# Extra units of an expert mixture: fixed experts and weights in SBUF, only the slot of rows looked up

**Profile.** One profiled execution on the slowest core, in us unless ns is written; L12 is line 12 of the kernel. 1 busy time (PEld: TensorE's weight loads), 2 busy tenths in 40 slices (PEclk: granted clock), 3 DMA queues, 4 the chain that ended last, 5 costly groups with the idle time before them and its releaser, 6 DMA issues.

```text
span 374.2 us, 9639 instructions
## 1 busy us (share of the span) xinstructions
PE 334.8 (89%) x2568; PEld 300.5 (80%) x2568; DVE 255.6 (68%) x998; ACT 194.5 (52%) x548; POOL 213.9 (57%) x235
## 2 busy tenths in 40 slices
PE   5899799999999999898799999999988899999910
PEld 3568678888888989787689999999877799999800
DVE  5988986989898999665556766566533236666640
ACT  2125366556464646564346777777544456556500
POOL 2011146576767676755564788787677702767780
PEclk9999999999999999999999999999999999999965
DMA  5949985121221111112789999996545546554110
GB/s 146 301 128 314 323 240 187 56 93 56 85 84 60 62 60 62 60 62 74 211 254 287 299 305 301 286 288 173 162 139 168 165 123 153 177 172 127 37 36 7
DMA packets 47366, 59.14 MB, mean 158 GB/s; under 512 B 6042, under 2 KB 35188, under 8 KB 47316
## 3 DMA queue, kind: packets, MB, share of 16 engines
q1 hardware_dynamic: 40532, 41.53, 38.5%
q0 software_dynamic: 6416, 16.88, 12.8%
q10 hardware_dynamic: 368, 0.13, 0.1%
HBM read 36.95 MB, written 21.56 MB: 156 GB/s over the span
## 4 chain that ended last, share of the span: by engine, by line
PE 62%; DVE 14%; issue 8%; POOL 5%; DVEq 4%; ACT 4%; DMA 1%; POOLq 0%; ACTq 0%
PE bank L681 13%; PE bank L657 12%; PE bank L571 7%; PE bank L558 5%; PE bank L572 3%; PE bank L503 3%; PE bank L488 3%; PE bank L504 3%; PE bank L489 3%; PE bank L528 3%; DVEq L349 2%; POOL rstdb L769 2%; POOL out_dram L773 2%; DVE pay L1333 2%; PE bank L515 1%
## 5 line engine op out<-in xcount | busy, mean ns | idle before, releaser
L882 ACT ACTIVATE hid<-bank,wb 128x128 f32<-128x128 f32 x312 | 89.0, 368 | 47.7 <-PE bank L657 44.0
L657 PE MATMUL bank<-x1T,wb 128*128 128x128 f32 (+1 forms) x624 | 83.9, 277 | 4.7 <-issue 4.3
L681 PE MATMUL bank<-w2all,hid 128*128 x624 | 85.2, 279 | 1.9 <-DVE pay L1333 0.8
L753 POOL DMA_INDIRECT slot_rows<-pay,sidx x64 | 67.8, 1059 | 32.1 <-issue 16.2
L657 PEld LDWEIGHTS bank<-x1T,wb 128*128 128x128 f32 x624 | 75.8, 192 | 7.5 <-issue 7.5
L681 PEld LDWEIGHTS bank<-w2all,hid 128*128 128x128 f32 x624 | 75.8, 192 | 5.9 <-issue 5.3
L773 POOL DMA_INDIRECT out_dram<-pay x64 | 63.5, 992 | 19.3 <-issue 13.0
L1327 DVE SCALAR_TENSOR_TENSOR pay<-bank,pay 128x128 f32<-128x128 f32 (+1 forms) x78 | 27.2, 348 | 42.6 <-PE bank L681 41.0
L744 POOL TENSOR_TENSOR rstd<-ve,half 128x4 f32<-128x4 f32 x16 | 17.6, 1098 | 62.3 <-DVE nm L999 62.3
L571 PE MATMUL bank<-s,hsb 128*128 128x128 f32 x256 | 41.1, 283 | 2.9 <-ACT hsb L835 2.3
L1333 DVE SCALAR_TENSOR_TENSOR pay<-bank,pay 128x128 f32<-128x128 f32 (+1 forms) x78 | 26.5, 339 | 19.5 <-issue 14.4
(11 more groups left out here) (200 smaller groups left out, 550.5 us busy)
## 6 DMA issues: line engine op xcount, KB each, us to landing
wb<-pair_weights SPq DMA_DIRECT2D x64, 258.0 KB
pay<-slot_rows SPq DMA_DIRECT2D x37, 136.0 KB
xg<-in_L_attn_u_dram SPq DMA_DIRECT2D x16, 256.0 KB, 4.0
wb<-expert_weights SPq DMA_DIRECT2D x28, 129.0 KB
pair_weights<-wall SPq DMA_DIRECT2D x2, 903.0 KB, 8.7
pair_weights<-wall SPq DMA_DIRECT2D x2, 774.0 KB, 10.4
pair_weights<-wall SPq DMA_DIRECT2D x2, 645.0 KB, 9.0
pair_weights<-wall SPq DMA_DIRECT2D x2, 516.0 KB, 7.8
```

The source lines that it names most:

```text
L657: last = mm(ps_h[v][k][:, b * P:(b + 1) * P], wb[m % DW][:, k, b * P:(b + 1) * P], columns[k], start=True, stop=True)
L681: last = mm(ps_y[v][:, k * P:(k + 1) * P], hid[v][:, k, b, :], w, start=b == 0, stop=b == HB - 1)
L753: pool.indirect_dma_start(rows_d, bass.IndirectOffsetOnAxis(ap=sidx[:, t:t + 1], axis=0), row(t).bitcast(I32), None).then_inc(scattered if ...
L882: last = act.activation(hid[v][:, k, b, :], ps_h[v][k][:, b * P:(b + 1) * P], ACT.Gelu, bias=wb[m % DW][:, k, HID + b:HID + b + 1])
```

**Old kernel.**

- time, median of 3: 376.06 us
- profiled execution: its time, its span: 376.03 us, 374.2 us
- TensorE matmul busy (share of span): 334.8 us (89%)
- TensorE weight load: 300.5 us (80%)
- VectorE: 255.6 us (68%)
- ScalarE: 194.5 us (52%)
- GpSimd: 213.9 us (57%)
- DMA, mean rate over the span: 158 GB/s
- chain that ended last: PE, DVE, issue, POOL: 62%, 14%, 8%, 5%

**Task.**

```python
T, D, H, E, TOP_K = 32 * 256, 128, 256, 8, 2         # all in float32
# first layer: a linear recurrence over each sequence (circulant state map), then a norm
x = layernorm(x + attn(x))
# second layer: a shared expert and the best 2 of 8 routed experts for each row, then a norm
probs = softmax(x @ router_w + router_b)
weights = probs where it is one of the row's two largest, else 0
shared = gelu(x @ sw1 + sb1) @ sw2 + sb2
expert_out[e] = gelu(x @ rw1[e] + rb1[e]) @ rw2[e] + rb2[e]
x = layernorm(x + shared + sum over e of weights[:, e] * expert_out[e])
```

**Patch.** There is one extra unit for each of the 27 steps between neighbouring bins (and a 28th, empty one). Its expert is the one that joins at that step, known when the kernel is built, so the table of experts goes, with its copy of the weights in DRAM and the 28 fetches of weights. The extra turns read first-layer weights and biases from `wall`, which holds all experts in SBUF, and the second-layer weights at fixed addresses. What is still computed on the chip is the slot of left rows in which the step lies (or an empty slot, 27), and the two slots of a turn are packed into one word. TensorE and VectorE load one word a turn for both units, ahead of the second layer and between the two multiply-adds. The eight weight buffers `wb` are counted by slots and no longer by turns.

```diff
@@ -42,6 +42,18 @@
 
 PAIRS = pair_order()
 NB = len(PAIRS)
+
+
+def joining():
+
+    steps = []
+    for i, (one, two) in enumerate(zip(PAIRS, PAIRS[1:])):
+        expert, = set(two) - set(one)
+        steps.append((expert, max((b for b in range(i + 1) if expert in PAIRS[b]), default=-1)))
+    return steps
+
+
+JOINS = joining()
 BLK = P
 ROWS = NB * T
 FIRST = NP - 2
...
+SLOTS = 32
...
-SLOTS_TURN, EXTRAS_TURN, TABLE_TURN = 1, 4, 7
+SLOTS_TURN = 1
...
-    member = np.array([[float(e in pair) for e in range(E)] for pair in PAIRS])
-    step = np.zeros((P, 3 + 2 * E + NB))
+    step = np.zeros((P, 3 + NB + 2 * NX))
     step[:NB, 0] = start
     step[:NB, 1] = 1 - words
     step[:NB, 2] = np.diff(words, prepend=0)
-    step[:NB, 3:3 + E] = member
-    step[:NB, 3 + E:3 + 2 * E] = -np.diff(member, axis=0, prepend=0)
-    step[:NB, 3 + 2 * E:] = np.eye(NB) - np.eye(NB, k=1)
+    step[:NB, 3:3 + NB] = np.eye(NB) - np.eye(NB, k=1)
+    for x, (_, last) in enumerate(JOINS):
+        step[x + 1, 3 + NB + x] = 1
+        step[last + 1, 3 + NB + NX + x] = 1
...
-    experts_d = nc.dram_tensor("expert_weights", (E, P, WROW), F32).ap()
...
         def word(eng, n):
             return eng.value_load(btab[0:1, n:n + 1], min_val=0, max_val=(ROWS - BLK) * E * E + E * E - 1)
 
-        def extra_word(eng, m, k):
+        def extra_word(eng, m):
+
+            x = m - FULL
+            return eng.value_load(xtab[0:1, x:x + 1], min_val=0, max_val=REST * SLOTS + REST)
+
+        def extra_slots(eng, m):
+            w = extra_word(eng, m)
+            return [nc.s_assert_within(eng.snap(a), 0, REST, skip_runtime_bounds_check_because=
+                                       "the word is made of two slots of left rows") for a in (w >> 5, w & (SLOTS - 1))]
+
+        def extra_expert(m, k):
 
             x = 2 * (m - FULL) + k
-            return eng.value_load(xtab[0:1, x:x + 1], min_val=0, max_val=REST * E)
-
-        def extra_slot(eng, w):
-            return eng.snap((w >> 3) + FULL, min_val=FULL, max_val=NT)
-
-        def extra_expert(eng, w):
-            return eng.snap(w & (E - 1), min_val=0, max_val=E - 1)
+            return JOINS[x][0] if x < len(JOINS) else 0
 
         def extras(m):
 
@@ -366,10 +380,6 @@
         def slot(m):
 
             return m if m < FULL else m - NXB if m >= FULL + NXB else None
-
-        def wb_landed(m):
-
-            return 16 * sum(2 if extras(i) else 1 for i in range(m % DW, m + 1, DW))
 
...
-                elif a == E - 1:
-                    sp.dma_start(experts_d.rearrange("e p c -> p e c"), wall[:, :, :]).then_inc(pair_in, 16)
-
-            def fetch_weights(m, at):
-                reused(sp, h_sb, 2 * (m - DW + 1))
-                sp.dma_start(wb[m % DW][:, :, :], pairs_d[bass.ds(at & (E * E - 1), 1)]
-                             .rearrange("o p k c -> (o p) k c")).then_inc(wb_in[m % DW], 16)
-
-            def fetch_extras(m):
-                reused(sp, h_sb, 2 * (m - DW + 1))
-                for k in range(2):
-                    expert = extra_expert(sp, extra_word(sp, m, k))
-                    sp.dma_start(wb[m % DW][:, k, :], experts_d[bass.ds(expert, 1)]
-                                 .rearrange("o p c -> (o p) c")).then_inc(wb_in[m % DW], 16)
+
+            def fetch_weights(n, at):
+                if n >= DW:
+                    sp.wait_ge(h_sb, 2 * (turn_of(n - DW) + 1))
+                sp.dma_start(wb[n % DW][:, :, :], pairs_d[bass.ds(at & (E * E - 1), 1)]
+                             .rearrange("o p k c -> (o p) k c")).then_inc(wb_in[n % DW], 16)
 
             def fetch_rows(n, at):
                 sp.dma_start(row(n).bitcast(I32), rows_d[bass.ds(at >> 6, BLK), :]).then_inc(xs_in[n % DW], 16)
 
             sp.wait_ge(table, 1)
-            sp.wait_ge(pair_in, (2 * (E - 1) + 1) * 16)
+            sp.wait_ge(pair_in, 2 * (E - 1) * 16)
             for n in range(4):
                 fetch_weights(n, word(sp, n))
             sp.wait_ge(scattered, FIRST * PT * 16)
-            for m in range(MB):
-                if m == EARLY:
+            for n in range(NT):
+                if n == EARLY:
                     sp.wait_ge(table, 2)
                     sp.wait_ge(scattered_last, (NT - FIRST * PT) * 16)
-                if m == FULL:
+                if n == FULL:
                     sp.wait_ge(table, 3)
-                if extras(m):
-                    fetch_extras(m)
-                    continue
-                at = word(sp, slot(m))
-                if m >= 4:
-                    fetch_weights(m, at)
-                if m < FULL:
-                    fetch_rows(m, at)
+                at = word(sp, n)
+                if n >= 4:
+                    fetch_weights(n, at)
+                if n < FULL:
+                    fetch_rows(n, at)
...
             def first_layer(m, columns):
                 v = m % 2
-                pe.wait_ge(wb_in[m % DW], wb_landed(m))
+                n = slot(m)
+                if n is not None:
+                    pe.wait_ge(wb_in[n % DW], n // DW * 16 + 16)
                 pe.wait_ge(xt_sb, min(m + 1, FULL))
                 reused(pe, h_sb, 2 * (m - 1))
                 for k in range(2):
+                    w = wall[:, extra_expert(m, k), :] if n is None else wb[n % DW][:, k, :]
                     for b in range(HB):
-                        last = mm(ps_h[v][k][:, b * P:(b + 1) * P], wb[m % DW][:, k, b * P:(b + 1) * P], columns[k], start=True, stop=True)
+                        last = mm(ps_h[v][k][:, b * P:(b + 1) * P], w[:, b * P:(b + 1) * P], columns[k], start=True, stop=True)
                     last.then_inc(h_ps, 1)
 
             def second_layer(m, experts):
@@ -665,33 +667,27 @@
                 more = ps_y[v][:, 2 * P:4 * P]
                 if m == SLOTS_TURN:
                     pe.wait_ge(extra_sb, 1)
-                    mm(more[0:REST, 0:E], inbin[:, 2, :], member[:, :], start=True, stop=True)
-                    mm(more[0:REST, E:2 * E], inbin[:, 0, :], routing("step", NB)[:, 3 + E:3 + 2 * E], start=True, stop=True)
-                    mm(more[0:1, P:P + REST], routing("step", NB)[:, 2:3], inbin[:, 0, :], start=True, stop=True)
-                if m == EXTRAS_TURN:
-                    pe.wait_ge(extra_sb, 2)
-                    mm(more[0:REST, 0:1], routing("before", REST)[:, 0:REST], extra[:, 1, E - 1:E], start=True, stop=True)
-                if m == TABLE_TURN:
-                    pe.wait_ge(extra_sb, 3)
-                    mm(more[0:1, 0:NX], onesf[0:REST, 0:1], xcount[:, :], start=True, stop=True)
+                    mm(more[0:1, 0:2 * NX], bt[:, 11:12], routing("step", NB)[:, 3 + NB:], start=True, stop=True)
+                    mm(more[0:1, P:P + REST], routing("step", NB)[:, 2:3], begun[:, :], start=True, stop=True)
                 for k in range(2):
                     pe.wait_ge(h_sb, 2 * m + k + 1)
                     for b in range(HB):
-                        w = w2all[:, bass.ds(experts[k], 1), b, :].rearrange("p o d -> p (o d)")
+                        if extras(m):
+                            w = w2all[:, experts[k], b, :]
+                        else:
+                            w = w2all[:, bass.ds(experts[k], 1), b, :].rearrange("p o d -> p (o d)")
                         last = mm(ps_y[v][:, k * P:(k + 1) * P], hid[v][:, k, b, :], w, start=b == 0, stop=b == HB - 1)
                 last.then_inc(y_ps, 1)
 
-            def columns_of(at):
-                return x1T[:, :].rearrange("p (s d) -> p s d", d=P)[:, bass.ds(at, 1), :].rearrange("p o d -> p (o d)")
-
+            slots_of = x1T[:, :].rearrange("p (s d) -> p s d", d=P)
             experts, columns = {}, {}
 
-            def look_up(m, k):
+            def look_up(m):
 
                 if extras(m):
-                    w = extra_word(pe, m, k)
-                    columns.setdefault(m, []).append(columns_of(extra_slot(pe, w)))
-                    experts.setdefault(m, []).append(extra_expert(pe, w))
+                    experts[m] = [extra_expert(m, k) for k in range(2)]
+                    columns[m] = [slots_of[:, FULL:, :][:, bass.ds(at, 1), :].rearrange("p o d -> p (o d)")
+                                  for at in extra_slots(pe, m)]
 
...
             def hidden(m):
                 v = m % 2
+                n = slot(m)
                 reused(act, y_ps, m - 1)
                 for k in range(2):
+                    w = wall[:, extra_expert(m, k), :] if n is None else wb[n % DW][:, k, :]
                     act.wait_ge(h_ps, 2 * m + k + 1)
                     for b in range(HB):
                         last = act.activation(hid[v][:, k, b, :], ps_h[v][k][:, b * P:(b + 1) * P], ACT.Gelu,
-                                              bias=wb[m % DW][:, k, HID + b:HID + b + 1])
+                                              bias=w[:, HID + b:HID + b + 1])
                     last.then_inc(h_sb, 1)
 
...
             def left_bins():
 
...
```

(80 more changed lines are left out.)

**Estimate beforehand.** TensorE was taken to set the pace in the second stage; 14 extra turns saving 0.71 us each give 9.9 us, all other terms 0, hence 366.2 us, range 364.0 to 370.5 us.

**Outcome.** New time over old: 0.9724, so faster.

The changed kernel took 366.26 us (median of four runs, 363.67 to 367.25) against 376.23 us; the ratio is 0.9724, 95% interval 0.9678 to 0.9769. The forecast was 366.2 us. When it was timed again beside other kernels, it took 363.42 us (five runs, 363.01 to 364.05) against 376.12 us, ratio 0.9661 (0.9648 to 0.9674).

What follows compares the result with a forecast made beforehand.

Steps and rivals of the forecast that it cites:

- Two word loads, slot and expert from each, and computed addresses hold the stream up: Second stage, extra turns: these together delay TensorE's instruction stream, making a turn 0.71 us longer than a left slot's turn.
- An extra turn goes from 2.59 us to near a left slot's turn, 1.88 us, which gives 9.9 us: Second stage: each of the 14 extra turns loses 0.71 us, 9.9 us in all; about 5 us if computed columns still delay.
- An 11th microsecond: Extra turns: the gain might reach an 11th microsecond if TensorE's instruction stream could run quite free.
- VectorE's longer look-up as the way to the other side: Extra turns: with the words still held, it brings turns to 2.7 us, kernel about 378 us; slower had chance 0.02.
- The table work of the early turns costs 0: Early turns: shortening the table work gains 0, since it lies beside a full PE.
- The fetches and the DRAM copy cost 0: Removing the fetches and the DRAM copy gains 0, since no wait of PE depended on them.
- Nothing is given back in the left slots: Left slots' turns: they move forward without loss, as GpSimd's 13.95 us idle exceeds the shift of 10 us.

**Why the prediction was right.**

**The main cause.** The time fell because TensorE's own instruction stream no longer holds up the 14 extra turns: they take 25.27 us and not 36.61 us, 11.34 us less, at a full granted clock both times. With the second word load of each turn and the computed experts and weight addresses put back together on TensorE, the changed kernel took 378.45 us and its extra turns 38.52 us. PEldq in the rows below is TensorE's sequencer, where the register instructions stand. What it did in the extra turns of the kernel before can be read from the instructions of its lines (count, then shortest/median/longest in ns); the first two rows are of the word loads, the last two of the second layer's addresses:

```profile
L354 PEldq TENSOR_LOAD <-xtab x28: 296/300/466, 264.6 to 301.2; - x28
L354 PEldq FUSED_REGOPS  x28: 151/151/151, 265.0 to 301.5; - x28
...
L681 PEldq FUSED_REGOPS  x56: 46/51/61, 268.6 to 303.1; - x56
L681 PEldq ALU_OP  x29: 32/32/36, 268.5 to 302.9; - x29
```

and in the kernel after (two rows of the word loads, one of the addresses of columns):

```profile
L364 PEldq TENSOR_LOAD <-xtab x13: 297/308/423, 268.2 to 288.8; - x13
L364 PEldq FUSED_REGOPS  x13: 151/151/151, 268.6 to 289.2; - x13
...
L659 PEldq FUSED_REGOPS  x26: 60/82/104, 269.9 to 290.4; - x26
```

Added up for one turn (with 0.02 us for the check of a word, and two addresses of columns at 0.08 to 0.10 us), register work is:

| kernel | word loads | register work, us a turn | a turn, us |
|---|---|---|---|
| after | 1 | 0.67 | 1.81 |
| left slots (both kernels) | 1 | 0.76 | 1.79 when nothing else waits |
| after, addresses put back | 1 | 0.97 | 2.14 |
| after, second load put back | 2 | 1.14 | 2.06 (loads apart), 2.09 (both ahead of the second layer) |
| before | 2 | 1.40 | 2.62 |
| after, both put back | 2 | 1.44 | 2.75 |

Up to about 0.76 us of it, a turn of 16 matmuls costs no more than the matmuls themselves, 1.79 us. Beyond that each part costs, and the second one more than the first: over the 14 turns the second load alone cost 3.6 us, the addresses alone 4.7 us, both together 13.3 us. About 1.2 us of the last figure are waits for VectorE's longer look-up. The sum is not the whole rule, as the computed addresses, which stand between the matmuls, cost more for their 0.3 us than the load for its 0.47 us. The Trainium skill (Perfetto Trace Analysis, "Sequencer Loop") says that the sequencer pushes engine instructions into a queue and carries out control instructions itself; these runs agree, as matmuls come late where register instructions were added ahead of them: with the addresses back, the second layer began 1.11 us after the first and not 0.89 us. It also says ("Identifying the Most-Contended Engine") that matmul busy time is a poor measure of TensorE and the busy share of its weight loads a better one. The trace agrees: in the 38.5 us around the extra turns of the kernel before, PE was busy for 33.42 us (87%) and its weight loads for 28.61 us (74%), where nearly a third of the turns' 36.61 us could be saved.

**Two word loads, slot and expert from each, and computed addresses hold the stream up: right.** The prediction took them as one thing, and only together do they account for the loss: with just one of them put back the kernel keeps most of the gain (368.10 us with the second load, 368.08 us with the experts and weight addresses, against 363.42 us for the changed kernel when it was timed again). The change was not tried from the other side, with one part taken out of the kernel before.

**An extra turn goes from 2.59 us to near a left slot's turn, 1.88 us, which gives 9.9 us: right in mechanism, mis-sized by 1.4 us.** The turns went from 2.62 to 1.81 us and the gain was 11.34 us. The 1.88 us, worth 1.0 us of the miss, was an average over a stretch in which not all turns run at the full pace. The first left turns, 305.74 - 303.95 = 1.79 us, were the measure to take. The 2.59 us, worth 0.4 us, was low because its stretch reached into the left slots' turns. An 11th microsecond stood in the prediction as what would come if the stream ran free, and it does: PE waited for nothing in the extra turns after.

**VectorE's longer look-up as the way to the other side (turns of 2.7 us, about 378 us): did not come.** With one word on TensorE, PE was busy for 25.25 of 25.25 us and never waited for VectorE. The look-up showed only with both of TensorE's parts put back, as 1.2 us of PE's waits.

**The table work of the early turns costs 0: wrong by 0.7 us.** In turns 4 and 7 the kernel before has a small matmul of the table between the two layers of a turn that was full:

```profile
208.77 1.06 PE L657 MATMUL bank<-x1T,wb 128*128 128x128 f32 x8
209.75 0.21 PE L676 MATMUL bank<-xcount,onesf 27*1 27x28 f32 x2
209.89 1.16 PE L681 MATMUL bank<-w2all,hid 128*128 x8
```

The second layer begins 1.12 us after the first and not 0.89 us, as in the turns beside it, and from first layer to first layer these two turns take 2.23 and 2.33 us, where the kernel after takes 1.90 and 2.00 us: 0.33 us each. Such work lies in TensorE's own order and not beside it. From the first turn to the last full slot's turn the kernels took 265.02 - 193.33 = 71.69 us and 266.46 - 195.46 = 71.00 us. With the last one, the full slots' turns took 74.01 us before and 72.79 us after; the other 0.5 us of these 1.22 us is the delay that the look-up for the first extra turn puts ahead of it.

**The fetches and the DRAM copy cost 0: right.** The kernel before without the 28 fetches took 376.57 us (ratio 1.0014, 0.9984 to 1.0043), with the DMA rate of the extra turns down from 150 to 54 GB/s. The changed kernel with the copy took 363.92 us beside 363.42 us without.

**Nothing is given back in the left slots, since GpSimd has 13.95 us to spare: right.** GpSimd's idle time before its next work there shrank to 3.81 us, it ended its backlog of output writes at 299.0 us as before (299.1), and the left slots and the end took 70.18 us against 70.25 us.

**The time itself** agreed to 0.1 us partly by luck. The terms that the prediction put too low (1.4 us in the extra turns, 0.7 to 1.2 us before them) were made up for by a first stage that was 2.13 us late in the profiled execution. Timed again, the changed kernel took 363.42 us, 2.8 us below the forecast; that is 0.6 us below the lower end of the stated range, 364.0 us. The two terms above, which were too low by 2.1 to 2.6 us together, account for most of the 2.8 us.

**What to carry to other kernels.**

- Where the matmuls of a stage are spaced wider than elsewhere at a full clock, count the register instructions of TensorE's sequencer in one turn. Here a turn of 16 matmul instructions (1.79 us) hid 0.76 us of them, and 0.97 us was too much.
- Costs in such a stream don't add. Here, from the kernel with both parts put back (38.52 us), taking one out brought 8.5 or 9.7 us, and taking out the other as well only the last 4.7 or 3.6 us. Judge both ends, by taking one out and by putting one back.
- Take the pace that a freed stage can reach from turns that nothing else holds up, not from an average over a stage with other waits.

**What the runs showed that was not expected.**

- Two parts that cost 3.6 and 4.7 us alone cost 13.3 us together.
- In the profiled execution of the changed kernel a small DMA landed 0.6 us later in the first stage than in the kernel before, and PE's idle time of 1.28 us was followed by matmuls at the lower clock (granted clock 0.50; 2.08 us for what takes 1.12 us); the work behind them started 1.64 us later. The first four executions of the changed kernel lay between 363.67 and 367.25 us, the next five between 363.01 and 364.05 us. Neither 20 KB more in the load ahead of it (376.39 against 376.31 us) nor the missing copy explains it, and its cause is not settled.
- Two word loads put together ahead of the second layer cost as much as two apart (extra turns of 29.25 and 28.85 us, against 25.27 us with one), though PE then shows no "issue" wait before the first layers at all.
